# Delta scan: both products of a chunk joined, state held stationary, solved triangles loaded straight into TensorE's tables

### What is the reference?

```python
def step(S, inp):
    qt, kt, vt, at, bt = inp
    v_hat = jnp.einsum('bij,bi->bj', S, kt)
    err = vt - v_hat
    S = at[:, None, None] * S + bt[:, None, None] * (kt[:, :, None] * err[:, None, :])
    o = jnp.einsum('bij,bi->bj', S, qt)
    return (S, o)
_, O = lax.scan(step, S0, (Q, Kh, V, alpha, beta))     # time first
```

### What was edited?

`advance` holds the state as the stationary operand and moves 64 columns past it: the two state matrices' half and the two outputs' half of the chunk in one product. `read` and its products are gone. The next state then comes out transposed, so VectorE turns it back with a transpose of its own. `prepare` is uniform: 32 products of 128 columns a pair, in place of 16 of 128 and 32 of 64. Per chunk, products go from 36 to 24 (advance 8 and 8, read 8 and none, `apply_solved` 8 and 8, `prepare` 12 and 8). The solved triangles go by DMA from DRAM straight into a table that GpSimd has set to zero, eight transfers to a step in place of one, and ScalarE no longer spreads them; nor does it mask `u`. The solving of the later units is set on other chunks, and gate and x come back in 16 pieces each. The diff, without declarations:

```diff
@@ -1804,13 +1804,13 @@
     AHEAD = 2
     SOLVE_OPS = 2 * (C - 1)
     EARLY_SOLVE = 16
+    NEXT_SOLVE = 26
     solve_at = {}
-    for n, first, slots in ((1, EARLY_SOLVE, range(0, 7)), (2, 0, range(12, 36)), (3, 0, range(44, 68))):
+    for n, first, slots in ((1, NEXT_SOLVE, range(0, 4)), (2, 0, range(8, 34)), (3, 0, range(40, 66))):
         todo = list(range(first, SOLVE_OPS))
         for place, at in enumerate(slots):
             solve_at[at] = [(n, op) for op in todo[place * len(todo) // len(slots):(place + 1) * len(todo) // len(slots)]]
-    copy_solved_at = {7: 1, 36: 2, 68: 3}
-    expand_at = {at: step for n, first in ((1, 12), (2, 41), (3, 73)) for at, step in zip(range(first, first + 4), range(n * STEPS_OF_UNIT, (n + 1) * STEPS_OF_UNIT))}
+    copy_solved_at = {4: 1, 34: 2, 66: 3}
...
@@ -1890,9 +1889,14 @@
                                  lanes[:, n % 2].rearrange("p z s t -> p z (s t)")).then_inc(solve_stored, 16)
                     sp.wait_ge(solve_stored, (n + 1) * 16)
                     for step in range(n * STEPS_OF_UNIT, (n + 1) * STEPS_OF_UNIT):
-                        if step >= 2:
-                            sp.wait_ge(spread_ready, 2 * (step - 1))
-                        sp.dma_start(loaded_rows[:, step % 2], dram["delta_solved"][step].rearrange("a p t -> p a t")).then_inc(rows_loaded[step % 2], 16)
+                        if n == 0:
+                            sp.wait_ge(spread_zeroed, 1)
+                        if n >= 2:
+                            sp.wait_ge(solved_ready, UNIT_BLOCKS * (n - 1))
+                        source = dram["delta_solved"][step].rearrange("a (g s) t -> g s a t", s=C)
+                        for at in range(P // C):
+                            sp.dma_start(spread[at * C:(at + 1) * C, step % 8, :, at % 2 * C:(at % 2 + 1) * C], source[at]
+                                         ).then_inc(rows_loaded[step % STEPS_OF_UNIT], 16)
 
                 def load_gamma(i):
...
@@ -2002,35 +2011,20 @@
                     i = pair // 2
                     groups = [(2 * pair + at, (2 * pair + at) % BANKS, (2 * pair + at) % GROUPS_OF_BLOCK) for at in range(2)]
                     if part == 0:
-                        pe.wait_ge(u_masked_ready, 2 * (i + 1))
-                        pe.wait_ge(k_rows_ready, 2 * (i + 1))
+                        pe.wait_ge(uw_ready, i + 1)
+                        pe.wait_ge(k_rows_ready, 4 * (i + 1))
                         pe.wait_ge(mix_ready, 2 * STEPS)
                         if pair >= BANKS // 2:
                             pe.wait_ge(halves_ready, 4 * (pair - BANKS // 2 + 1))
-                        for tile in range(CT):
-                            for r in range(ROW_TILES):
-                                to, at = slice(W * r, W * r + W), slice(tile * P + W * r, tile * P + W * r + W)
-                                for _, bank, g in groups:
-                                    rows_of = slice(W * g, W * g + W)
-                                    nc.tensor.matmul(work[to, bank, tile * P:(tile + 1) * P], uw[rows_of, i % 2, 0, at], movers[rows_of, i, :, tile, r],
-                                                     start=tile == 0, stop=True, skip_group_check=True, tile_position=(W * g, W * r))
-                    for tile in (part,):
+                    for tile in range(CT):
                         for r in range(ROW_TILES):
                             to, at = slice(W * r, W * r + W), slice(tile * P + W * r, tile * P + W * r + W)
                             for _, bank, g in groups:
                                 rows_of = slice(W * g, W * g + W)
-                                nc.tensor.matmul(work[to, bank, 256 + tile * 64:256 + (tile + 1) * 64], kv[rows_of, 0, tile, i * P + W * r:i * P + W * r + W],
-                                                 u_masked[rows_of, i % 2, :, at], start=False, stop=True, skip_group_check=True,
-                                                 tile_position=(W * g, W * r))
+                                mm = nc.tensor.matmul(work[to, bank, (2 * part + tile) * P:(2 * part + tile + 1) * P], uw[rows_of, i % 2, part, at],
+                                                      movers[rows_of, i, :, tile, r], start=part == 0 and tile == 0, stop=True, skip_group_check=True,
+                                                      tile_position=(W * g, W * r))
                     if part == 1:
-                        for tile in range(CT):
-                            for r in range(ROW_TILES):
-                                to, at = slice(W * r, W * r + W), slice(tile * P + W * r, tile * P + W * r + W)
-                                for _, bank, g in groups:
-                                    rows_of = slice(W * g, W * g + W)
-                                    mm = nc.tensor.matmul(work[to, bank, 384 + tile * 64:384 + (tile + 1) * 64], uw[rows_of, i % 2, 1, at],
-                                                          movers[rows_of, i, 2:4, tile, r], start=False, stop=True, skip_group_check=True,
-                                                          tile_position=(W * g, W * r))
                         mm.then_inc(prepared_pair, 1)
 
                 def advance(chunk):
@@ -2039,29 +2033,15 @@
                     pe.wait_ge(state_ready, chunk + 1)
                     if half == 0:
                         pe.wait_ge(step_ready, group + 1)
-                    if chunk + 1 == CHUNKS:
-                        return
+                    by_half = "p (w s t) -> p w s t"
                     for tile in range(CT):
-                        at = 256 + tile * 64 + half * W
                         for r in range(ROW_TILES):
                             part = slice(W * r, W * r + W)
-                            mm = nc.tensor.matmul(work[part, group % BANKS, at:at + W], steps_of_state[part, group % STEPS_KEPT, tile, half],
-                                                  state[part, chunk % 4, tile], start=False, stop=True, skip_group_check=True,
-                                                  tile_position=(W * r, W * r))
+                            mm = nc.tensor.matmul(work[part, group % BANKS, (CT + tile) * P:(CT + tile + 1) * P].rearrange(by_half, w=4, s=2)[:, :, half],
+                                                  state[part, chunk % 4, tile],
+                                                  steps_of_state[part, group % STEPS_KEPT, tile].rearrange("p w t -> p (w t)").rearrange(by_half, w=4, s=2)[:, :, half],
+                                                  start=False, stop=True, skip_group_check=True, tile_position=(W * r, W * r))
                     mm.then_inc(sums_ready, 1)
-
-                def read(group):
-
-                    for half in range(2):
-                        for tile in range(CT):
-                            at = slice(384 + tile * 64, 384 + (tile + 1) * 64)
-                            for r in range(ROW_TILES):
-                                part = slice(W * r, W * r + W)
-                                to = work[part, group % BANKS, at].rearrange("p (h t) -> p h t", h=2)[:, :, half * C:(half + 1) * C]
-                                mm = nc.tensor.matmul(to, state[part, (2 * group + half) % 4, tile],
-                                                      steps_of_state[part, group % STEPS_KEPT, tile, 2:4, half * C:(half + 1) * C],
-                                                      start=False, stop=True, skip_group_check=True, tile_position=(W * r, W * r))
-                    mm.then_inc(read_ready, 1)
 
                 for w in range(2):
...
@@ -2122,35 +2097,19 @@
                     act.wait_ge(solve_step, (n + 1) * SOLVE_OPS)
                     nc.scalar.activation(lanes[:, n % 2], solved[:].rearrange("p z r u -> p z u r"), ACT.Copy).then_inc(solve_copied, 1)
 
-                def spread_rows(step):
-                    n = step // STEPS_OF_UNIT
-                    act.wait_ge(rows_loaded[step % 2], (step // 2 + 1) * 16)
-                    if n >= 2:
-
-                        act.wait_ge(solved_ready, UNIT_BLOCKS * (n - 1))
-                    for half in range(2):
-                        nc.scalar.activation(spread[:, step % 8, :, half * C:(half + 1) * C], loaded_rows[:, step % 2], ACT.Copy,
-                                             scale=parity[:, half:half + 1]).then_inc(spread_ready, 1)
-
-                def mask_u(i):
-
-                    act.wait_ge(uw_ready, i + 1)
-                    if i >= 2:
-                        act.wait_ge(prepared_pair, 2 * (i - 1))
-                    for half in range(2):
-                        nc.scalar.activation(u_masked[:, i % 2, half], uw[:, i % 2, 1], ACT.Copy, scale=parity[:, half:half + 1]).then_inc(u_masked_ready, 1)
-
...
@@ -2219,8 +2168,10 @@
 
                     pool.wait_ge(rows_copied, step_of(i, 1) + 1)
                     for half in range(2):
```

(98 more changed lines are left out.)

3 lines of the change are left out of this document (removed).

### What did one profiled run look like?

The page is one execution under the profiler, slowest core; times in us unless marked ns, Lnnn a source line. Parts: engine busy times, 40 slices in busy tenths (PEclk is TensorE's granted clock), DMA queues, the critical chain, the costliest instruction groups (busy, mean ns, idle before and its releaser), DMA issues. The chain is left out here.

```text
span 1302.7 us, 29812 instructions; the slowest of 8 cores (1289.4 to 1302.7 us)
## 1 busy us (share of the span) xinstructions
PE 926.6 (71%) x12846; PEld 432.3 (33%) x12846; DVE 660.0 (51%) x1098; ACT 562.7 (43%) x809; POOL 291.1 (22%) x287
## 2 busy tenths in 40 slices
PE   5789936645555555568658888997388989899546
PEld 2333314445455545433222333522022222222111
DVE  3533974654433412125544428599555555555123
ACT  4357785523131311144466435376045544545322
POOL 0000528813332323100011125277000000000002
PEclk9789975555555555569799999998599999999768
DMA  4014004342120201201010010000343333330210
GB/s 136 2 35 155 7 1 63 62 51 57 28 45 19 45 16 24 76 22 66 1 40 1 1 48 14 1 1 0 92 106 82 89 84 82 87 87 17 71 60 17
DMA packets 109035, 61.46 MB, mean 47 GB/s; under 512 B 79664, under 2 KB 93760, under 8 KB 108224
## 3 DMA queue, kind: packets, MB, share of 16 engines
q1 hardware_dynamic: 108384, 59.43, 18.9%
q0 software_dynamic: 512, 0.02, 0.0%
HBM read 25.96 MB, written 13.77 MB: 30 GB/s over the span
## 5 line engine op out<-in xcount | busy, mean ns | idle before, releaser
L1362 DVE TENSOR_REDUCE att_heads_maxima<-att_heads_peek 128x1 f32<-128x1024 f32 x119 | 145.7, 1224 | 113.7 <-PE att_heads_peek L1271 113.7
L1346 ACT ACTIVATE att_heads_probs<-att_heads_scores 128x1024 f32<-128x1024 f32 x128 | 130.5, 1024 | 155.9 <-PE att_heads_scores L1293 155.9
L1293 PE MATMUL att_heads_scores<-att_heads_q,att_heads_k 128*128 128x512 f16 (+1 forms) x512 | 133.5, 385 | 2.4 <-DVE att_heads_maxima L1362 2.4
L2358 DVE TENSOR_TENSOR delta_scan_state<-delta_scan_work,delta_scan_decays 128x64 f32<-128x64 f32 x127 | 28.4, 224 | 180.7 <-PE delta_scan_work L2048 180.0
L2154 ACT ACTIVATE delta_scan_kept_rows<-delta_scan_work,delta_scan_parity 128x64 f32<-128x64 f32 x128 | 33.1, 309 | 192.6 <-PE delta_scan_work L2061 192.6
L1271 PE MATMUL att_heads_peek<-att_heads_k,att_heads_q 112*128 112x512 f16 x238 | 73.2, 389 | 51.0 <-DVE att_heads_maxima L1362 25.9
L2048 PE MATMUL delta_scan_work<-delta_scan_state,elta_scan_steps_of_state 32*32 32x32 f32 x2032 | 69.2, 239 | 26.9 <-issue 25.3
L1293 PEld LDWEIGHTS att_heads_scores<-att_heads_q,att_heads_k 128*128 128x128 f16 (+1 forms) x512 | 45.0, 98 | 103.1 <-issue 48.6
L1397 POOL DMA_DIRECT2D att_heads_q<-att_heads_shift_row x16 | 8.5, 532 | 281.2 <-DVE att_heads_shift_row L1374 281.2
L1308 PE MATMUL att_heads_out<-att_heads_probs,att_v 128*32 128x512 f32 x512 | 68.2, 605 | 0.1
L1994 PE MATMUL delta_scan_shared<-delta_scan_k_read,main_x 32*32 32x32 f32 x2048 | 45.7, 236 | 26.1 <-issue 22.0
(11 more groups left out here) (290 smaller groups left out, 1935.1 us busy)
## 6 DMA issues: line engine op xcount, KB each, us to landing
att_heads_k<-att_hel_k SPq DMA_DIRECT2D x96, 128.0 KB, 2.3
ffn_experts<-in_expert SPq DMA_DIRECT2D x2, 2056.0 KB
att_o<-att_heads_out_copy SPq DMA_DIRECT2D x16, 256.0 KB, 2.4
att_heads_q<-att_hel_q SPq DMA_DIRECT2D x96, 32.0 KB, 1.9
att_heads_k<-att_dot_k SPq DMA_DIRECT2D x48, 64.0 KB, 2.2
main_x<-in_x SPq DMA_DIRECT2D x4, 512.0 KB, 10.8
delta_kept_x<-main_x SPq DMA_DIRECT2D x1, 2048.0 KB, 8.3
delta_kept_gate<-delta_gate SPq DMA_DIRECT2D x1, 2048.0 KB, 11.9
```

What stands on the lines that cost most here:

```text
L1293: mm = nc.tensor.matmul(scores[:, t % 2, j], k[0:rows, slot, number, tile * P:(tile + 1) * P], q[0:rows, slot, number], start=number == 1, ...
L1346: nc.scalar.activation(probs[:, t % PROBS], scores[:, t % 2], ACT.Exp, scale=LOGIT_SCALE).then_inc(probs_ready, 1)
L1362: nc.vector.tensor_reduce(maxima[:, tile, part:part + 1], flat(peek_place(g)), AX.X, ALU.max).then_inc(peek_read, 1)
```

### What were the times without the change?

| | |
|---|---|
| time, median of three | 1303.51 us (1301.42 to 1308.93) |
| profiled execution | 1304.52 us; span of its slowest core, number 7, 1302.7 us |
| spans of the cores | 1289.4 to 1302.7 us |
| PE, DVE, ACT, POOL busy over the span | 71%, 51%, 43%, 22% |
| instruction queue q8 over the span | 106 packets, 1.74 MB |
| instruction queue q8 from 282 to 563 us | 69 packets, 1.13 MB |
| PE busy, 382 to 482 us | 54.48 of 100 us (3048 records), weight loads 49.19 us, granted clock 0.50 |
| DVE busy, the same 100 us | 35.35 us |

### Did it help?

The kernel now needs 4.5% less time.

| | before | after |
|---|---|---|
| time, median | 1306.22 us | 1246.97 us |
| ratio, 95% interval | | 0.9545 (0.9501 to 0.9588) |
| profiled execution; its slowest core | 1304.52 us; 1302.7 us | 1247.69 us; 1245.9 us |
| first state update, median of 8 cores | 279.5 us | 286.4 us |
| first to last state update | 276.9 us (271.6 to 280.2) | 203.1 us (197.8 to 209.4) |

The lower rows are medians over the eight cores of the profiled execution, with the lowest and highest core in brackets.

What follows compares the result with a forecast made beforehand. It took the fixed-pace refill of TensorE's instruction stream as the loop's bound. 92 us saved, less 12 for overlaps and 3 before the loop, gave 77 us less, 1226 us; 8 in 10 between 1203 and 1256 us.

Steps and rivals of the forecast that it cites:

- What bounded the loop: Chunk loop: TensorE's instruction stream, refilled at a fixed pace, sets the 279 us, not arithmetic or the dependent chain.
- The pace: Chunk loop: instruction refills every 3.85 us; about 73 periods fall to 49, 187 us, saving 92 us.
- gave back 12 us: Chunk loop: allowance for chain and stream sometimes adding, with VectorE's solving operations in the same list; 12 us.
- The chain: State to state in the loop: 0.78 us grows to about 1.25 us with transpose, wider products and weight load; 160 us.
- The case that was feared: Chunk loop: update, transpose and long solving operation in a row cost 2.3 us a chunk, 1318 us; slower 0.04.
- The way into the loop: Before the loop: first table waits for GpSimd's zeroing and more transfers; up to 5 us, 3 us in the sum.

### Why the forecast had the direction and the cause, and 18 us too much of the saving

The forecast was 77 us less, 1226 us; measured were 59 us less, 1247 us.

- **What bounded the loop.** The forecast took TensorE's list of instructions, and how fast it arrives, as the bound, and not the arithmetic or the chain from state to state. This was right, and it is the main cause of the gain: per chunk, TensorE's 32x32 products fell from 36 to 24, four instructions each, so the 128 chunks need 48 blocks of 256 instructions in place of 72, and the loop went from 276.9 to 203.1 us, with 91 us fewer stops in which TensorE waited for nothing that the profile shows. That the stops are the wait for instructions shows in the traces: each lies 256 of TensorE's instructions behind the last, or a multiple of 256, and TensorE restarts about 1.4 us after a packet of the instruction queue has ended. It was not less to execute: TensorE executed 157.3 us in the loop before and 154.0 us after. The run that bears this out kept everything of the change but wrote each of `prepare`'s products as two of half the columns: 32 products per chunk, the same columns, and the loop took 256.2 us, with 1294 and 1307 us as the times, nearly all of the gain lost. Of the 53 us that the loop lost again, 37 were stops, and 24 were longer execution, less 8 of shorter waits for the state. The opposite case, as many instructions with fewer columns, has no measurement.
- **The pace.** The forecast took 3.85 us a block as fixed, 49 blocks as 187 us, and gave back 12 us, because chain and stream would sometimes add and because VectorE's solving operations stand in the same list as the state's update. The sum was about right, 199 against 203 us, in part by luck. Of the 72 and 48 blocks, 68 and 45 lie between the first and the last state update, so a block took 4.07 us before (3.85 is the median) and 4.51 us after. At the earlier 4.07 us, 45 blocks would be 183 us; the 20 us above that have two sources which no run divides. Some 20 of the 45 blocks now end without a stop: executing them, and waiting for the state (26.5 us in all in place of 1.3), took longer than the next block took to arrive. And the blocks arrive somewhat later: from TensorE's entering one block to the next being ready it is about 4.3 us on the average, in place of 4.05, by the begin and length of the instruction packets and the 1.4 us from a packet's end to TensorE's restart. The solving operations, half of the reason given, were not it: with those of the loop left out TensorE waited 17.5 us for the state, the stops grew from 24.0 to 32.8 us, and the loop still took 203.9 us.
- **The chain.** A bare step from state to state was forecast at 1.25 us and is 1.28 us, 0.25 us of it the transpose. At 164 us for 128 chunks it stays under the loop's 203 us. The case that was feared, 2.3 us a chunk when update, transpose and a long solving operation follow one another, did not come about: 203.1 us are 1.60 us a chunk. The longer chain shows as TensorE's 26.5 us of waits; the 9 us of them that the solving operations caused cost the loop nothing, and for the rest this is not shown.
- **The way into the loop: the term was mis-sized.** What the zeroing and the transfers ahead of the loop cost was put at 3 us; the first state update comes 7 us later. The zeroing by GpSimd (3.5 us) holds up 32 transfers, which go out over 17.4 us where 4 took 6.0 us. With the triangles loaded in one transfer a step and spread by ScalarE again, and all else of the change kept, the first update was back at 279.9 us and the whole kernel took 1231.9 us, 15 us less. ScalarE's copies, 0.9 us a step, had held the start up less than the transfers that replaced them.
- **The way out: a term was missing.** Nothing was counted behind the loop; it is 8 us. The 16 pieces of x and the last gammas go through one queue, and the last gamma was issued after the loop had ended, behind the pieces. With the gammas issued first, that stretch was 7.1 us in place of 14.6, and the kernel took 1240.7 us.

The sum by stretches is -73.8 + 7.0 + 8.0 = -58.8 us, against 59.3 us measured.

### What carries over to other kernels?

When an engine stops at even distances for nothing that the profile shows, whatever line it is on, count its instructions between the stops, and compare the packets of the instruction queue. Many small products can cost more in arriving than in executing: here a block of 256 instructions was executed in 2.3 us and took 4.1 us of the loop. Then joining two into one of twice the columns pays even if it puts an operation more on the dependent chain. When such a bound is eased, look at both ends of the stage: one transfer became eight, and one queue carried what the next stage could wait for ahead of what it could not. A copy that leaves an idle engine for more transfers in the queue has not become free.

### What was not expected of the hardware?

- The stops in TensorE's stream. In the kernel before they took 115 of the loop's 277 us; the instruction queue carried 69 packets and 1.13 MB from 282 to 563 us, about 16 KB each, and a 32x32 product is four instructions. The Trainium skill, "Runtime: NRT & Kernel Launch", section "Instruction fetch mechanics", says that the instruction memory is a FIFO refilled in blocks of 16 KiB, 256 instructions, the next one fetched while the current one executes, and calls the cost mostly hidden. The packets' size agrees with this trace; that the cost is mostly hidden does not, and the measurement decides: 115.3 us of stops over the loop's 68 blocks are 1.7 us a block.
- When the next instructions come. In the traces of the kernels before and after, the next instruction packet begins 1.25 and 1.40 us after TensorE enters a block (medians over all cores and blocks of the loop), lasts 1.08 and 1.06 us, and where TensorE stopped for it, it restarts 1.40 and 1.42 us after the packet's end. By the packet's begin TensorE had started 173 of the block's 256 instructions in the kernel before and 126 in the kernel after, so the packet does not wait for a fixed share of the block. Why some packets come later than others is not settled.
- VectorE's transpose of 128x64 f32 in 32x32 blocks is 245 ns, in one instruction, about the price of the 224 ns update ahead of it.
